# Spline graph convolution: four bodies per loop turn, 19 picked tiles of 56 instead of 20, and dense products in pairs of column halves

## What was changed

A loop turn becomes four bodies; the first three pick 5 tiles and gather 9, the fourth picks 4 and gathers 10. The aggregation of a body's 14 tiles is done in one piece, between the third and the fourth fifth of the next body's picks, and waits for all gathers and the picked rows of its body. VectorE adds the windows of both groups of 7 with picks for the body after the next between them, then makes the basis products, and then adds the picked parts for the next body. The gather indices have four buffers instead of two. The dense stage takes two chunks at a time, one into each half of TensorE's columns, with their matmuls alternating; the chunks are now of 4, 4, 4, 4, 3, 3, 2 and 1 blocks.

```diff
-    R = 5
-    DT = BT - R
-    DMA_TILES = [min(SIZES[g], max(0, DT - START[g])) for g in range(G)]
-    PAIRS = -(-EDGES // (E * 2 * BT))
-    BODIES = PAIRS * 2
+    PICKS = [5, 5, 5, 4]
+    Q = len(PICKS)
+    R = max(PICKS)
+    GATHERS = [BT - r for r in PICKS]
+    DT = max(GATHERS)
+    DMA_TILES = [[min(SIZES[g], max(0, d - START[g])) for g in range(G)] for d in GATHERS]
+    QUADS = -(-EDGES // (E * Q * BT))
+    BODIES = QUADS * Q
...
+    XCHUNKS = [(c, min(CB, NB - c)) for c in range(0, NB, CB)]
+    DENSE_PAIRS = [((0, 4), (4, 4)), ((8, 4), (12, 4)), ((16, 3), (19, 3)), ((22, 2), (24, 1))]
+    CHUNKS = [chunk for pair in DENSE_PAIRS for chunk in pair]
+    HALVES = [slice(0, C), slice(C, 2 * C)]
...
+        idx = sb("idx", [E, Q, DT], i32)
...
-                def gather_body(j, b, first=False):
+                def gather_body(j, b):
                     for g in range(G):
-                        if DMA_TILES[g] == 0:
+                        if DMA_TILES[b][g] == 0:
                             continue
                         if g == 0:
-                            pool.wait_ge(s_idx[b], j + (l * PAIRS + 1))
-                        if first and l == 0:
-                            pool.wait_ge(s_mm[g], 1)
-                        else:
-                            pool.wait_ge(s_mm[g], j * 2 + (l * BODIES + b))
+                            pool.wait_ge(s_idx[b], j + (l * QUADS + 1))
+                        pool.wait_ge(s_mm[g], j * Q + (l * BODIES + b + 1))
                         pool.sem_inc(s_go, 1)
-                        for t in range(START[g], START[g] + DMA_TILES[g]):
-                            pool.indirect_dma_start(xg[:, b, t, :], None, table,
+                        for t in range(START[g], START[g] + DMA_TILES[b][g]):
+                            pool.indirect_dma_start(xg[:, b % 2, t, :], None, table,
                                                     bass.IndirectOffsetOnAxis(idx[:, b, t:t + 1], 0),
-                                                    ).then_inc(s_gather[b][g], 16)
-                gather_body(0, 0, first=True)
-                if l == 0:
+                                                    ).then_inc(s_gather[b], 16)
+                if l == 0:
+                    gather_body(0, 0)
                     pool.wait_ge(s_quad, 1)
                     pool.wait_ge(s_zero, 2)
                     make_basis(nc.gpsimd, 2, BT, T).then_inc(s_shared, 1)
-                gather_body(0, 1, first=True)
-                with pool.Fori(1, PAIRS) as j:
-                    for b in range(2):
+                    for b in range(1, Q):
+                        gather_body(0, b)
...
+            def third_next_indices(l, j, b, wrap=0):
+                freed = b - 1
+                if freed >= 0:
+                    act.wait_ge(s_gather[freed], j * (16 * GATHERS[freed]) + 16 * GATHERS[freed] * (l * QUADS + 1))
+                else:
+                    act.wait_ge(s_gather[Q - 1], j * (16 * GATHERS[Q - 1]) + 16 * GATHERS[Q - 1] * (l * QUADS))
+                place_indices(j * Q + (b + 3 - wrap), b + 3)
+            def second_next_by_lane(l, j, b):
+                to = b % 2
+                act.wait_ge(s_src_b[to], j * (8 * Q) + 16 * ((l * BODIES + b + 2) // 2 + 1))
+                act.wait_ge(s_pick, j * (Q * FIFTHS) + (l * BODIES + b + 1) * FIFTHS)
+                n = PICKS[(b + 2) % Q] * E
+                nc.scalar.activation(src_p[:, to, 0:n], src_b[:, to, 0:n], ACT.Identity, bias=lane[:]).then_inc(s_lane, 1)
...
-            def keep_picked(slot, body):
+            def keep_picked(body, b):
                 act.wait_ge(s_used, body * FIFTHS + FIFTHS)
-                act.wait_ge(s_mm[G - 1], body)
-                nc.scalar.copy(xg[:, slot, DT:BT], ps_p[slot][:, :, 0:C]).then_inc(s_kept, 1)
+                act.wait_ge(s_mm[G - 1], body + 1)
+                nc.scalar.copy(xg[:, b % 2, GATHERS[b % Q]:BT],
+                               ps_p[b % 2][:, 0:PICKS[b % Q], 0:C]).then_inc(s_kept, 1)
+            def run_body(l, j, b, placed=False, last=False):
+                body = j * Q + (l * BODIES + b)
+                if not last or l == 0 or b < Q - 2:
+                    second_next_by_lane(l, j, b)
+                if not placed and (not last or l == 0 or b < Q - 3):
+                    third_next_indices(l, j, b, wrap=BODIES if last and b >= Q - 3 else 0)
+                if not last or b < Q - 1:
+                    keep_picked(body + 1, b + 1)
...
+                def activate(n):
+                    c, m = CHUNKS[n]
+                    act.wait_ge(s_dense, l * len(DENSE_PAIRS) + n // 2 + 1)
+                    half = HALVES[n % 2]
+                    nc.scalar.activation(acc[C:2 * C, KH - 1, c * P:(c + m) * P], ps_d[n // 2][half, 0:m * P],
+                                         ACT.Relu, bias=bias[l][half, :]).then_inc(s_relu, 1)
+                for n in range(len(CHUNKS) + 3):
+                    if n < len(CHUNKS) and n % 2 == 0:
+                        activate(n)
+                        activate(n + 1)
...
-                def pick_fifth(slot, body, q):
+                def pick_fifth(body, b, q):
+                    tiles = PICKS[b % Q]
                     pe.wait_ge(s_pick, body * FIFTHS + (q + 1))
                     for j in range(q * NQ, (q + 1) * NQ):
-                        for r in range(R):
+                        for r in range(tiles):
                             last = nc.tensor.matmul(
-                                ps_p[slot][:, r, 0:3 * C], pick[:, j, r * E:(r + 1) * E],
+                                ps_p[b % 2][:, r, 0:3 * C], pick[:, j, r * E:(r + 1) * E],
                                 parts[:, j].rearrange("p n c -> p (n c)"),
-                                start=(j == 0 and r % 2 == 0), stop=(j == NB - 1 and (r % 2 == 1 or r == R - 1)))
+                                start=(j == 0 and r % 2 == 0), stop=(j == NB - 1 and (r % 2 == 1 or r == tiles - 1)))
                     last.then_inc(s_used, 1)
-                def multiply(g, i, b):
-                    body = i * 2 + (l * BODIES + b)
-                    pe.wait_ge(s_rhs[g], body + 1)
-                    if DMA_TILES[g]:
-                        pe.wait_ge(s_gather[b][g], i * (16 * DMA_TILES[g]) + 16 * DMA_TILES[g] * (l * PAIRS + 1))
-                    for u in range(SIZES[g]):
-                        t = START[g] + u
-                        if t == DT:
-                            pe.wait_ge(s_picked, body + 2)
-                        for cols, ks in ((slice(0, C), slice(0, KH)), (slice(C, 2 * C), slice(KH, K))):
-                            n = (ks.stop - ks.start) * W
-                            last = nc.tensor.matmul(ps_e[g][cols, u * KH * W:u * KH * W + n], xg[:, b, t, :],
-                                                    rhs[:, t, ks, :], start=True, stop=True)
-                    last.then_inc(s_mm[g], 1)
+                def multiply(i, b):
+                    body = i * Q + (l * BODIES + b)
+                    pe.wait_ge(s_gather[b], i * (16 * GATHERS[b]) + 16 * GATHERS[b] * (l * QUADS + 1))
+                    pe.wait_ge(s_picked, body + 2)
+                    for g in range(G):
+                        pe.wait_ge(s_rhs[g], body + 1)
+                        for u in range(SIZES[g]):
+                            t = START[g] + u
+                            for cols, ks in ((HALVES[0], slice(0, KH)), (HALVES[1], slice(KH, K))):
+                                n = (ks.stop - ks.start) * W
+                                last = nc.tensor.matmul(ps_e[g][cols, u * KH * W:u * KH * W + n], xg[:, b % 2, t, :],
+                                                        rhs[:, t, ks, :], start=True, stop=True)
+                        last.then_inc(s_mm[g], 1)
                 def run_body(i, b, pick_next=True):
-                    body = i * 2 + (l * BODIES + b)
-                    multiply(0, i, b)
+                    body = i * Q + (l * BODIES + b)
                     if pick_next:
                         pe.wait_ge(s_picked, body + 1)
                         for q in range(AHEAD):
-                            pick_fifth(1 - b, body + 1, q)
-                    multiply(1, i, b)
+                            pick_fifth(body + 1, b + 1, q)
+                    multiply(i, b)
                     if pick_next:
                         for q in range(AHEAD, FIFTHS):
-                            pick_fifth(1 - b, body + 1, q)
+                            pick_fifth(body + 1, b + 1, q)
...
-                for n, (c, m) in enumerate(CHUNKS):
-                    if n >= 4:
-                        pe.wait_ge(s_relu, l * len(CHUNKS) + n - 4 + 1)
+                    pe.wait_ge(s_w, 16 * 10)
+                for p, pair in enumerate(DENSE_PAIRS):
                     for k in range(KH):
-                        last = nc.tensor.matmul(ps_d[n % 4][C:2 * C, 0:m * P], wst[l][:, k, :],
```

(219 more changed lines are left out.)

7 lines of the change are left out of this document (2 added, 5 removed).

## What the kernel has to compute

```python
def spline_conv(x, src, dst, pseudo, W, root, bias, n_nodes):
    b0 = _quad_basis(pseudo[:, 0])
    b1 = _quad_basis(pseudo[:, 1])
    B = (b0[:, :, None] * b1[:, None, :]).reshape(pseudo.shape[0], NUM_K)   # NUM_K = 9
    x_src = x[src]
    msg = B[:, 0:1] * (x_src @ W[0])
    for k in range(1, NUM_K):
        msg = msg + B[:, k:k + 1] * (x_src @ W[k])
    out = jax.ops.segment_sum(msg, dst, num_segments=n_nodes)
    return out + x @ root + bias
...
h = jax.nn.relu(spline_conv(x, src, dst, pseudo, W1, root1, b1, N_NODES))
h = jax.nn.relu(spline_conv(h, src, dst, pseudo, W2, root2, b2, N_NODES))
...
x = _layernorm(x + h, axis=-1)
```

## The kernel as it stood

| | before |
|---|---|
| time, median of 3 runs | 1526.69 us (1525.32 to 1526.75) |
| profiled execution | 1525.34 us, span 1523.5 us |
| PE busy | 1471.1 us (97%) |
| VectorE busy | 1218.2 us (80%) |
| GpSimd busy | 1047.2 us (69%) |
| ScalarE busy | 194.7 us (13%) |
| chain that ended last | PE 94%; picks (L560) 76%, aggregation (L579) 13%, dense products (L627) 4% |
| granted TensorE clock, mean | 0.991 |

### Its profile

The page is one execution under the profiler, slowest core; times in us unless marked ns, Lnnn a source line. Parts: engine busy times, 40 slices in busy tenths (PEclk is TensorE's granted clock), DMA queues, the critical chain, the costliest instruction groups (busy, mean ns, idle before and its releaser), DMA issues.

```text
span 1523.5 us, 55091 instructions
## 1 busy us (share of the span) xinstructions
PE 1471.1 (97%) x20528; PEld 1382.8 (91%) x20528; DVE 1218.2 (80%) x5033; ACT 194.7 (13%) x413; POOL 1047.2 (69%) x1033
## 2 busy tenths in 40 slices
PE   3899999999999999999899999999999999999987
PEld 3899999999999999999569999999999999999972
DVE  7988888888888888888558888888888888888853
ACT  5310110101010101011121101111010101010102
POOL 8877777777777777777157777777777777777721
PEclk9999999999999999999999999999999999999999
DMA  4111111111111111111011111111111111111100
GB/s 102 29 39 37 36 37 37 38 38 36 37 37 36 37 37 36 37 37 36 7 43 40 38 37 37 37 37 38 39 37 37 37 37 36 37 37 36 32 11 21
DMA packets 58543, 55.95 MB, mean 37 GB/s; under 512 B 27994, under 2 KB 41994, under 8 KB 58417
## 3 DMA queue, kind: packets, MB, share of 16 engines
q0 software_dynamic: 32256, 33.09, 11.8%
q1 hardware_dynamic: 26258, 22.46, 5.0%
HBM read 53.68 MB, written 1.80 MB: 36 GB/s over the span
## 4 chain that ended last, share of the span: by engine, by line
PE 94%; DVE 3%; ACT 2%; issue 1%; DMA 0%; DVEq 0%; POOL 0%; POOLq 0%; SPq 0%
PE bank L560 76%; PE bank L579 13%; PE bank L627 4%; ACT acc L455 1%; DVE stage L655 1%; DVE basis L295 1%; DVE acc L798 0%; PE bank L508 0%; DVE stage L686 0%; PE bank L539 0%; DMA stage<-in_src_dram 0%; PE bank L546 0%; ACT stage L388 0%; ACT stage L386 0%; ACT stage L387 0%
## 5 line engine op out<-in xcount | busy, mean ns | idle before, releaser
L560 PE MATMUL bank<-parts,stage 125*128 125x192 bf16 x14000 | 1196.9, 247 | 4.9 <-issue 2.3
L560 PEld LDWEIGHTS bank<-parts,stage 125*128 125x128 bf16 x14000 | 1146.4, 98 | 15.0 <-issue 2.8
L686 DVE TENSOR_SCALAR stage<-src_p 125x640 bf16<-125x640 f16 x2800 | 825.1, 330 | 2.2 <-PE bank L560 2.2
L333 POOL DMA_INDIRECT xg<-in_x_dram,idx x504 | 506.0, 1004 | 195.9 <-issue 137.7
L333 POOL DMA_INDIRECT xg<-h_dram,idx x504 | 502.2, 996 | 182.5 <-issue 133.8
L798 DVE TENSOR_TENSOR acc<-acc,bank 128x40 f32 x1568 | 291.3, 186 | 52.7 <-PE bank L579 33.4
L579 PEld LDWEIGHTS bank<-rhs,xg 128*64 128x64 f32 x6272 | 201.0, 137 | 38.8 <-issue 34.6
L579 PE MATMUL bank<-rhs,xg 128*64 128x40 f32 (+1 forms) x6272 | 225.9, 227 | 3.6 <-DVE rhs L704 2.7
L431 ACT COPY xg<-bank 128x320 f32<-128x320 f32 x112 | 47.6, 425 | 1240.7 <-PE bank L560 1240.7
L831 DVE TENSOR_TENSOR xg<-xg,bank 128x320 f32<-128x320 f32 x112 | 54.6, 487 | 172.4 <-ACT xg L431 171.5
L704 DVE TENSOR_TENSOR rhs<-basis,hot 128x504 f32<-128x504 f32 x224 | 152.9, 683 | 16.2 <-DVE hot L697 8.0
(11 more groups left out here) (74 smaller groups left out, 174.3 us busy)
## 6 DMA issues: line engine op xcount, KB each, us to landing
src_b<-src_dram SPq DMA_DIRECT2D x112, 156.2 KB
xg<-in_x_dram,idx POOLq DMA_INDIRECT x504, 2.5
xg<-h_dram,idx POOLq DMA_INDIRECT x504, 2.5
x_rows<-in_x_dram SPq DMA_DIRECT2D x1, 781.2 KB
stage<-in_edge_attr_dram SPq DMA_DIRECT2D x1, 768.0 KB
h_dram<-h_rows SPq DMA_DIRECT2D x6, 125.0 KB
out_dram<-h_rows SPq DMA_DIRECT2D x6, 125.0 KB
stage<-in_src_dram SPq DMA_DIRECT2D x1, 384.0 KB
```

The source lines that it names most:

```text
L333: pool.indirect_dma_start(xg[:, b, t, :], None, table, bass.IndirectOffsetOnAxis(idx[:, b, t:t + 1], 0),).then_inc(s_gather[b][g], 16)
L560: last = nc.tensor.matmul(ps_p[slot][:, r, 0:3 * C], pick[:, j, r * E:(r + 1) * E], parts[:, j].rearrange("p n c -> p (n c)"),  start=(j = ...
L686: return nc.vector.tensor_scalar(pick[:, j, :], src_p[:, slot], float(P * j - MID), None, ALU.is_equal)
```

## Measured

New time over old: 0.9706, so faster.

| | before | after |
|---|---|---|
| median time | 1526.06 us (1525.32 to 1526.75, 4 runs) | 1481.39 us (1478.28 to 1483.62, 4 runs) |
| ratio, 95% interval | | 0.9706 [0.9683, 0.9729] |
| profiled execution | 1525.34 us, span 1523.5 us | 1483.38 us, span 1481.6 us |
| start to the first dense product of layer 0 | 744.4 us | 731.0 us |
| from there to layer 1's first pick | 35.0 us | 27.2 us |

The change makes the kernel 2.9% faster. The stages add up to the difference of the spans: the two loops win 13.4 + 15.2 = 28.6 us, the two dense stages 7.8 + 10.5 = 18.3 us, and 4.9 us are lost behind the last computation. The four times of the changed kernel lie in two pairs 4 to 5 us apart (1478.3 and 1479.4, 1483.4 and 1483.6), and the profiled one is of the upper pair; that the pairs differ in this last stage is likely, but only one of the four was profiled.

What follows compares the result with a forecast made beforehand. The prediction took TensorE to bound the kernel where the change acts, with GpSimd just under it. From 1526.7 us it took 50 us for the loop and 18 us for the dense stage: 1459 us, range 1442 to 1486 us.

Steps and rivals of the forecast that it cites:

- That TensorE bounded the loop, and that one picked tile fewer per four bodies takes 59 us from it: Loop, both layers: TensorE sets the pace; 25 pick matmuls fewer, 2.1 us in each of 28 turns, save 59 us.
- That GpSimd would need 46.8 us a turn, just under TensorE's 47.5: Loop: 37 gathers of 0.996 us plus 0.27 us issue need 46.8 us per four bodies, leaving 0.7 us.
- That TensorE needs 47.5 us a turn, since joining the aggregation moves no work: Loop: four bodies need 47.5 us of TensorE instead of 49.6; the joined aggregation moves no work.
- That the loop brings 50 us: Loop, both layers: 59 us, less 10 us allowed for waits and loop ends, gives about 50 us.
- That the column halves would run at once and the dense stage would bring 18 us: Dense stage, two layers, about 54 us: halves running at once, held somewhat likelier, save 18 us in the likeliest case.
- That the kernel could end slower with the loop at 50 us a turn and no overlap in the dense stage: Loop and dense stage: GpSimd or VectorE falls behind, turns take 50 us or more, about 1540 us; slower: chance 0.04.

## Afterwards

### Why the gain was less than forecast, and where it came from

The kernel went from 1526.06 to 1481.39 us. The forecast was 1459 us with a range of 1442 to 1486: the direction and the range held, and the likeliest value was 22 us too low. Inside the range the parts did not come as forecast: the loop fell 21 us short, and the dense stage met its 18. The main cause of the outcome is that the work moved from TensorE went to GpSimd, which was nearly full. A turn of the loop then needs 48.4 us of GpSimd and only 47.0 of TensorE, and TensorE waited 41.0 us for gathers to land, where it had waited for none. With six gathers of 37 left out of each turn these waits were gone and the two loops were 28 us shorter.

- **That TensorE bounded the loop, and that one picked tile fewer per four bodies takes 59 us from it: right.** Its pick matmuls fell from 14000 to 13300. With 31 gathers a turn instead of 37, which leaves part of the rows ungathered, and the same picks the kernel took 1446.92 us: that is the time when GpSimd is not in the way, and the loops then win 57 us against the kernel before.
- **That GpSimd would need 46.8 us a turn, just under TensorE's 47.5: this term was mis-sized, and it is the step that failed.** A gather takes 1.31 us from start to start (459 in 600.9 us of busy and idle time between 100 and 700 us), so 37 need 48.4 us. The forecast took the idle time that the page puts down to "issue" (133.8 us) and divided it by all 504 gathers, 0.27 us each. But the page lists one releaser for each gap, and in many bodies the gap ahead of a gather stands under ScalarE's index write. The gaps that do stand under "issue" are 889 in both layers, 271.6 us together, so 0.31 us each, and every other gather has such a gap too. With a slightly longer gather (1.004 us instead of 0.996) that is 0.04 us more per gather and 1.6 us more a turn, and it turned "just under" into "just over".
- **That TensorE needs 47.5 us a turn, since joining the aggregation moves no work: too much by half a microsecond.** Joined, the aggregation takes 1.76 us a body and not 1.88, so TensorE's need is 40.0 + 4 x 1.76 = 47.0 us. The gap to GpSimd's 48.4 us is therefore 1.4 us a turn, or 39 us in 28 turns. The run with fewer gathers, 34.5 us faster than the changed kernel, shows 19.1 us of it in layer 1 but only 9.1 in layer 0, where GpSimd starts 17 us ahead of TensorE; the remaining 6 us of that run's gain lie mostly behind the last computation.
- **That the loop brings 50 us: it brought 28.6** (13.4 us up to the dense stage of layer 0, 15.2 us in the loop of layer 1). With five picked tiles in every body and all else of the change kept, the kernel took 1507.62 us, so the moved tile alone is worth 26 us. Moving a second tile made it worse, 1499.87 us: GpSimd was full already. In the loops that cost 24 us, two thirds of what a fixed price of 1.31 us per gather gives; the gathers were 6 to 8 ns shorter there, 7.5 us in all, and GpSimd waited 4 us less at the start. Why they were shorter stays open.
- **That the column halves would run at once and the dense stage would bring 18 us: right.** It brought 18.3 us (7.8 and 10.5). Twenty fp32 instructions of 375 columns, alternating between the halves, took 3.32 us, where the old pace gives 6.5 us. With the two halves one after the other the kernel took 1490.30 us, 8.9 us more, so the alternation is worth half of the gain; even then the halves overlapped in part. The Trainium skill, "TensorE: Matmul & The Clock Gate", Part 3 (Packing small matmuls), says that matmuls at different positions of the array run concurrently in it; the trace agrees, with these 3.32 us.
- **That the kernel could end slower with the loop at 50 us a turn and no overlap in the dense stage: neither came.** Past its first turn, layer 0's turns took 48.0 us in the mean and layer 1's 48.2, near GpSimd's 48.4, and the halves did overlap.

Three smaller losses were not foreseen. The last aggregation of a layer now waits 7.5 us for its gathers (a part of the 41.0 us), since GpSimd runs behind TensorE to the end. TensorE stands idle from 715.6 to 723.1 us there, and its granted clock is 0.50 between 722 and 735 us, which is its lower level of 1.2 GHz; so that aggregation takes 3.21 us instead of 1.82, and the dense stage begins slowly, as it also did before the change (0.58 from 744.4 to 749 us). The third body of layer 0 waits 7.1 us for VectorE, which makes the basis tables of all tiles first. And 9.4 us pass behind the last computation in the profiled execution after, 4.5 before. There the trace shows GpSimd's closing drain, 9.5 us long where it took 1.9 us before, but not what makes it long; other executions of the changed kernel were 4 to 5 us shorter.

### What to carry to other kernels

When work moves from a full engine to one that looks 69% busy, reckon the second engine's need per turn from the start-to-start time of its instructions on the timeline, gaps included; busy shares, and idle time averaged over gathers whose gaps are listed under another cause, hide that it has no room. Where the two engines' needs lie within a few per cent, the optimum is narrow: here one tile of 56 moved won 26 us, and a second one lost 18 us. Independent products of 64 output rows, as in this dense stage, can be put into the two column halves of TensorE, alternating instruction by instruction; the order mattered here, for 9 us of 18.

### What the runs showed of the hardware that was not expected

While VectorE makes the basis tables, two gathers take four times their usual length. GpSimd and VectorE in the changed kernel's first body:

```profile
60.74 1.07 POOL L341 DMA_INDIRECT xg<-in_x_dram,idx  x1 [0.30 <-issue]
...
61.24 8.38 DVE L306 TENSOR_TENSOR basis<-stage 128x2310 f32<-128x2310 f32 x2
...
62.11 4.12 POOL L341 DMA_INDIRECT xg<-in_x_dram,idx  x1 [0.30 <-issue]
...
66.53 3.79 POOL L341 DMA_INDIRECT xg<-in_x_dram,idx  x1 [0.30 <-issue]
...
70.63 0.94 POOL L341 DMA_INDIRECT xg<-in_x_dram,idx  x1 [0.30 <-issue]
```

The two long gathers, 4.12 and 3.79 us, end within a microsecond after VectorE's two long products of two SBUF operands, and the next is at 0.94 us again. In the loop single gathers vary between 0.94 and 1.4 us, and the longest fall beside VectorE's products for the aggregation, which also read two SBUF operands:

```profile
523.85 1.28 DVE L730 TENSOR_TENSOR rhs<-basis,hot 128x504 f32<-128x504 f32 x2
...
523.96 1.40 POOL L341 DMA_INDIRECT xg<-in_x_dram,idx  x1 [0.30 <-issue]
...
525.66 0.94 POOL L341 DMA_INDIRECT xg<-in_x_dram,idx  x1 [0.31 <-issue]
```

The Trainium skill, "SBUF — State Buffer", section "SBUF: two separate sides", says that VectorE and GpSimd share a pair of SBUF ports as an exclusive lock that is held for a whole instruction, and that VectorE takes it for an operation with two SBUF inputs only against a GpSimd operation that reads SBUF. These rows agree with that, if a gather, whose indices lie in SBUF, counts as such an operation; that it is this lock is not shown. It would make GpSimd's price per gather depend on what VectorE does; no run here took VectorE's work away to show how much of the loop's mean of 1.00 us over the least of 0.94 us comes from it.
